# A linear-attention layer with a memory: the start of its first step reordered, and products of zeros put ahead of it

### What is the reference?

```python
def L0_attn_ref(x, Wq, Wk, Wv, Wo, betas):          # x: (2, 2048, 256), after a layer norm
    q, k, v = heads(x @ Wq), heads(x @ Wk), heads(x @ Wv)     # 16 heads of 128, segments of 64 rows
    beta = sigmoid(betas)
    def step(carry, seg):
        mem, z = carry
        qq, kk, vv = seg
        sigma_q, sigma_k = elu(qq) + 1.0, elu(kk) + 1.0
        scores = where(causal_mask, einsum('bhsk,bhtk->bhst', qq, kk) / scale, -inf)
        att_dot = softmax(scores) @ vv
        att_mem = sigma_q @ mem / (sigma_q @ z)
        delta = vv - sigma_k @ mem / (sigma_k @ z)
        mem_new = mem + einsum('bhsk,bhsv->bhkv', sigma_k, delta)
        z_new = z + sigma_k.sum(rows)
        att = beta * att_mem + (1.0 - beta) * att_dot
        return (mem_new, z_new), att.reshape(Bsz, SEG, H * DV) @ Wo
    return scan(step, (0, 1 / DK), segments)
...
x = x + L0_attn_ref(layernorm(x), Wq, Wk, Wv, Wo, betas)
x = x + L0_ffn_ref(layernorm(x), ...)   # 32 experts, top 4 of 2 groups, and a shared expert
```

### What does the change do?

For group 0 the keys' weights are split before the transposed rows are. For the groups 1 to 3 the order of loading and splitting is keys, queries, values in place of keys, values, queries, and group 1's three parts are split at three places (the keys' between `sigma_k` and `sigma_q` of step 0's own group, the others inside step 0) and waited for one by one on TensorE. The first scores are formed ahead of the keys' transposes. TensorE multiplies zeros 28 times before it waits for the rows, and 7 times after the gate's transposes; the products are not read.

```diff
--- before.py
+++ after.py
@@ -96,6 +96,8 @@
     H3 = HG - 1
 
     HB = HG // 2
+
+    IDLE = 28
     WR, WC = 8, 2
 
     MID_FIRST, MID_THEN = 4, 7
@@ -298,7 +300,8 @@
 
     ROWS = [slice(0, SEG), slice(SEG, BLK)]
 
-    FIRST = [1, 2, 0]
+
+    FIRST = [[1, 2, 0]] + [[1, 0, 2]] * (NG - 1)
 
     def chain(kind, j):
 
@@ -324,7 +327,7 @@
     @block.sync
     def _(sp):
         def load_w(g):
-            for m in FIRST:
+            for m in FIRST[g]:
                 if g:
                     sp.wait_ge(w_arrived[m], 16 * g)
                 w = io[("Wq", "Wk", "Wv")[m]].rearrange("(c p) n -> p c n", p=128)
@@ -694,7 +697,7 @@
                       ).then_inc(s["bt_arrived"], 16)
 
         def split_hi(g, i):
-            m = FIRST[i]
+            m = FIRST[g][i]
             act.wait_ge(w_arrived[m], 16 * (g + 1))
             nc.scalar.activation(w_hi[:, g, m, :, :].rearrange("p c n -> p (c n)"),
                                  w_land[:, g, m, :, :].rearrange("p c n -> p (c n)"), ACT.Copy
@@ -772,8 +775,9 @@
                     rows[:, :, seg, g, :], seg_bank[seg][:, :].rearrange("p (a m) -> p a m", m=HG * QR),
                     ACT.Copy).then_inc(s["att_ready"], 1)
 
+        split_hi(0, 0)
         xt_hi_part(1)
-        for i in range(3):
+        for i in range(1, 3):
             split_hi(0, i)
         act.wait_ge(s["bt_arrived"], 16)
         nc.scalar.activation(bt[0], betas, ACT.Exp, scale=-1.0).then_inc(s["bt_exp"], 1)
@@ -784,9 +788,10 @@
                              ).then_inc(s["gwt_ready"], 1)
         for seg in range(2):
             values(0, seg)
+        split_hi(1, 0)
         for h in range(2):
             queries(0, h)
-        for i in range(3):
+        for i in range(1, 3):
             split_hi(1, i)
         for h in range(2):
             key_rows(0, h)
@@ -1165,8 +1170,9 @@
         x_stats(1)
         x_newton(1, 0, NEWTONS)
         x_apply()
+        split_lo(0, 0)
         xt_lo_part(1)
-        for i in range(3):
+        for i in range(1, 3):
             split_lo(0, i)
         dve.wait_ge(s["bt_exp"], 1)
         link = link_on(dve, s["bt_ready"], 0)
@@ -1183,10 +1189,9 @@
         dve.wait_ge(s["zero_ready"], 2)
         for h in range(2):
             sigma_k(0, h)
+        split_lo(1, 0)
         for h in range(2):
             sigma_q(0, h)
-        for i in range(3):
-            split_lo(1, i)
 
         def shared_mul(g, fc):
             dve.wait_ge(s2["sil_ready"], FC * g + fc + 1)
@@ -1231,6 +1236,8 @@
                                         ).then_inc(s["s_max"], 1)
                 delta(n, 0)
 
+                if first and g == 0:
+                    split_lo(1, 1)
                 if g == 1 and not first:
                     x1_newton(blk, 1, 1)
                 if g == 3 and not first:
@@ -1244,6 +1251,8 @@
                     gate_scores(blk)
                 if g == 3 and not first:
                     gate_top(blk)
+                if first and g == 0:
+                    split_lo(1, 2)
                 if last:
                     earliest((1, 1, 0, 0)[g])
                 state_last(n, g, 0)
@@ -1632,6 +1641,10 @@
             nc.tensor.transpose(bank_a[0:B * E, 0:BLK], pick[:, :, :].rearrange("p b e -> p (b e)"),
                                 ident[:, :]).then_inc(s["pickt_mm"], 1)
 
+
+        pe.wait_ge(s["zero_ready"], 1)
+        for _ in range(IDLE):
+            mm(chain_q[0:SEG, 0:SEG], zero[:, 0:SEG], zero[:, 0:SEG], start=True, stop=True)
         pe.wait_ge(s["ident_ready"], 6)
         pe.wait_ge(s["x_normed"], 1)
         x_transposes()
@@ -1640,6 +1653,8 @@
             ins = nc.tensor.transpose(bank_s[:, c * E:(c + 1) * E], gw[:, c * 128:(c + 1) * 128],
                                       ident[0:E, 0:E])
         ins.then_inc(s["gwt_mm"], 1)
+        for _ in range(IDLE // 4):
+            mm(chain_q[0:SEG, 0:SEG], zero[:, 0:SEG], zero[:, 0:SEG], start=True, stop=True)
         pe.wait_ge(s["xt_lo_ready"], 1)
         pe.wait_ge(s["w_lo_done"], 1)
         for h in range(2):
@@ -1651,10 +1666,10 @@
         for h in range(2):
             pe.wait_ge(s["k_sig"], h + 1)
             project_t(h, 0, 0).then_inc(s["q_mm"], 1)
+        pe.wait_ge(s["gwt_ready"], 1)
+        scores(0, True)
         for h in range(2):
             key_transposes(0, h)
-        pe.wait_ge(s["gwt_ready"], 1)
-        scores(0, True)
 
         def shared_half(g, fc, which):
             w, bank_w, done = ((sg, bank_g, "g_mm"), (su, bank_u, "u_mm"))[which]
@@ -1755,7 +1770,7 @@
                     if g == NG - 1:
                         pe.wait_ge(s["xt_lo_ready"], blk + 2)
                     if first and g + 1 < NG:
-                        pe.wait_ge(s["w_lo_done"], 3 * (g + 2))
+                        pe.wait_ge(s["w_lo_done"], 3 * (g + 1) + 1)
                     for h in range(2):
                         pe.wait_ge(s["ksig_ready"], 2 * n + h + 1)
                         project_t(h, gn, 1).then_inc(s["k_mm"], 1)
@@ -1768,6 +1783,8 @@
                     attended_transposes(n - 1)
                 update(n, 0)
                 if nxt:
+                    if first and g + 1 < NG:
+                        pe.wait_ge(s["w_lo_done"], 3 * (g + 1) + 2)
                     for h in range(2):
                         pe.wait_ge(s["k_sig"], 2 * (n + 1) + h + 1)
                         project_t(h, gn, 0).then_inc(s["q_mm"], 1)
@@ -1784,6 +1801,8 @@
                     pe.wait_ge(s["x_normed"], blk + 2)
                     x_transposes()
                 if nxt:
+                    if first and g + 1 < NG:
+                        pe.wait_ge(s["w_lo_done"], 3 * (g + 2))
                     project_v(0, gn)
                 probability_transposes(n)
                 if nxt:
```

### What does the profiler show before the change?

The page is one execution under the profiler, slowest core; times in us unless marked ns, Lnnn a source line. Parts: engine busy times, 40 slices in busy tenths (PEclk is TensorE's granted clock), DMA queues, the critical chain, the costliest instruction groups (busy, mean ns, idle before and its releaser), DMA issues.

```text
span 1661.9 us, 42644 instructions
## 1 busy us (share of the span) xinstructions
PE 1622.4 (98%) x17190; PEld 1417.8 (85%) x17190; DVE 1140.1 (69%) x3509; ACT 884.0 (53%) x1955; POOL 497.8 (30%) x438
## 2 busy tenths in 40 slices
PE   6899999999999999999999999999999999998898
PEld 5798999899998999899998989998999989986555
DVE  6865758586775857585776758575776757588544
ACT  5564646465564646465664646364654646462131
POOL 2332323232332323232333313232333323230361
PEclk9999999999999999999999999999999999999999
DMA  5102121201202121211103021212112021327957
GB/s 184 49 21 78 32 80 33 79 27 54 65 29 78 41 72 34 83 35 55 53 30 89 29 75 30 86 34 69 37 44 75 29 78 28 89 90 220 312 97 215
DMA packets 121780, 122.06 MB, mean 73 GB/s; under 512 B 24032, under 2 KB 101296, under 8 KB 121456
## 3 DMA queue, kind: packets, MB, share of 16 engines
q1 hardware_dynamic: 118224, 113.52, 22.8%
q0 software_dynamic: 3328, 5.81, 1.8%
q10 hardware_dynamic: 32, 0.01, 0.0%
HBM read 94.90 MB, written 24.40 MB: 72 GB/s over the span
## 4 chain that ended last, share of the span: by engine, by line
PE 93%; DVE 5%; issue 1%; ACT 1%; DMA 0%; DVEq 0%; ACTq 0%
PE bank_p L1490 23%; PE bank_v L1608 14%; PE chain_k L1563 6%; PE chain_k L1541 6%; PE bank_a L1498 5%; PE bank_v L1498 5%; PE chain_q L1541 5%; PE bank_s L1511 4%; PE bank_a L1579 3%; PE chain L1541 3%; PE bank_p L1521 3%; PE bank_a L1590 2%; PE bank_v L1590 2%; PE bank_s L1596 2%; PE chain L1563 2%; PE bank_p L1665 1%
## 5 line engine op out<-in xcount | busy, mean ns | idle before, releaser
L592 POOL TENSOR_TENSOR step_place<-step_place 128x512 f32<-128x512 f32 x128 | 166.8, 1304 | 575.4 <-ACT step_place L738 426.5
L760 ACT ACTIVATE step_place<-chain_q,step_place 128x128 f32<-128x128 f32 x384 | 112.9, 367 | 226.0 <-DVE step_place L994 226.0
L1608 PE MATMUL bank_v<-step_place 128*128 128x256 f32 x1024 | 227.0, 383 | 0.7 <-ACT step_place L771 0.7
L1490 PE MATMUL bank_p<-xt_hi,w_hi 128*128 128x256 f32 x1024 | 220.3, 297 | 4.8 <-DVE w_lo L915 3.6
L1608 PEld LDWEIGHTS bank_v<-step_place 128*128 128x128 f32 x1024 | 194.4, 191 | 29.7 <-issue 2.6
L1490 PE MATMUL bank_p<-xt_hi,w_lo 128*128 128x256 f32 x1024 | 206.8, 284 | 0.0
L1490 PE MATMUL bank_p<-xt_lo,w_hi 128*128 128x256 f32 x1024 | 206.6, 283 | 0.0
L629 POOL TENSOR_TENSOR step_place<-step_place 128x512 f32<-128x512 f32 x64 | 69.3, 1083 | 434.1 <-DVE step_place L1258 434.1
L1490 PEld LDWEIGHTS bank_p<-xt_hi,w_hi 128*128 128x128 f32 x1024 | 158.8, 192 | 24.4 <-issue 13.5
L982 DVE SCALAR_TENSOR_TENSOR step_place<-step_place,bank_p 128x512 f32<-128x512 f32 x128 | 87.5, 684 | 109.3 <-ACT bank_p L732 109.2
L1490 PEld LDWEIGHTS bank_p<-xt_hi,w_lo 128*128 128x128 f32 x1024 | 160.2, 193 | 0.0
(11 more groups left out here) (221 smaller groups left out, 3950.0 us busy)
## 6 DMA issues: line engine op xcount, KB each, us to landing
step_place<-in_L_attn_Wo_dram SPq DMA_DIRECT2D x128, 256.0 KB, 2.7
step_place<-beta_all SPq DMA_DIRECT2D x64, 256.0 KB, 3.4
expert_place<-in_L_ffn_w_dram SPq DMA_DIRECT2D x24, 512.0 KB, 7.8
expert_sums<-zero SPq DMA_DIRECT2D x16, 272.0 KB, 4.9
expert_rows<-rows_place SPq DMA_DIRECT2D x15, 288.0 KB, 2.3
step_place<-in_L_attn_x_dram SPq DMA_DIRECT2D x16, 256.0 KB, 4.0
turned<-in_L_attn_x_dram SPq DMA_DIRECT2D x16, 256.0 KB, 3.8
x_rows<-rows_place SPq DMA_DIRECT2D x16, 256.0 KB, 2.8
```

Of the source, the lines that this page charges most:

```text
L592: nc.gpsimd.tensor_tensor(dl[seg][:, :, 0:DK], val[:, seg, :, :], beta_rows[:, :, :], ALU.mult).then_inc(s["vb_ready"], 1)
L760: ins = nc.scalar.activation(to[:, j, :], t[:, at:at + DK], ACT.Copy, scale=rd[:, seg, r:r + 1])
L1490: ins = mm(out, w[:, g, m, c, col], x[:, c, :, :].rearrange("p s t -> p (s t)"), start=i == 0, stop=i == len(parts) - 1)
L1608: ins = mm(bank_v[:, b * D:(b + 1) * D], att[:, b * PIECES + i, :], wo[:, i % WR, :], start=(i == 0 and b == 0), stop=(i == PIECES - 1), s ...
```

### How fast was the old version?

| | before |
|---|---|
| time, median of 3 runs | 1663.28 us (1662.52 to 1663.74) |
| the profiled execution's own time | 1663.68 us |
| its span | 1661.9 us |
| TensorE (PE) busy | 1622.4 us, 98% |
| PE weight loads (PEld) busy | 1417.8 us, 85% |
| VectorE (DVE) busy | 1140.1 us, 69% |
| ScalarE (ACT) busy | 884.0 us, 53% |
| GpSimd (POOL) busy | 497.8 us, 30% |
| the chain that ended last | PE 93%, DVE 5%, issue 1%, ACT 1% |

### What did the forecast say?

VectorE bounds the kernel before the first step, TensorE (98% busy) from there on. Terms 1.2 + 0.9 + 1.6 = 3.7 us, with later VectorE effects an estimated 4 us, gave 1659.3 us, range 1657.9 to 1661.5 us.

### Faster or slower?

The kernel needs nearly the same time, 0.29% less.

| | before | after |
|---|---|---|
| time, median | 1663.22 us (8 runs, 1662.52 to 1663.74) | 1657.96 us (8 runs, 1657.38 to 1659.48) |
| ratio, 95% interval | | 0.9971 (0.9962 to 0.9979) |
| the profiled execution's own time | 1663.68 us | 1659.05 us |
| its span | 1661.9 us | 1657.3 us |

The account below looks back on a forecast made before the run.

Parts of the forecast that it names:

- The first keys' subtraction ahead of the rows' low part: VectorE before the first queries: first subtraction done while rows are transposed, so the chain ends about 1.2 us sooner.
- The scores no longer stand between the last feature map and the numerators: First step, after the last queries' feature map ends at 26.12 us: scores out of the numerators' way, 0.9 us gained.
- Group 1's keys no longer wait 1.62 us for three subtractions: Group 1's keys: their part is done while VectorE otherwise waits, so the wait goes, 1.6 us gained.
- about 0.3 us more is left of the rest: VectorE's deltas about 1 us sooner, against two moved parts of about 1.2 us each; 3.7 us becomes an estimated 4 us.
- The zeros add nothing by themselves: First keys and values on TensorE: zeros may raise its rate, but both end ahead of VectorE's fill either way.
- the way to the other side: TensorE idles some 3 us before queries, then loses some 3 us; VectorE loses 2 us: about 1664.3 us; slower given 0.03.
- What is gained in the first 40 us reaches the end unchanged: From the first step on TensorE sets the time, 98% busy, so its work's early gain carries through to the end.
- its third term: Group 1's keys losing their wait for all three subtractions (4.84 us): 1.6 us of the 3.7 us sum.

### Why was the prediction right, and where it missed?

The measured outcome is 5.26 us by the medians (1663.22 to 1657.96 us); 4.0 us were forecast (1659.3 us, 1657.9 to 1661.5 us). **The main cause is the order of work in the first step, worth 4.31 us**: with the whole change but without any products of zeros, GpSimd's softmax subtraction of step 1 started at 48.06 us, before at 52.37 us. That start is called the mark of a step here. From the mark of step 4 to that of step 63 the kernels before and after take the same to 0.01 us, and behind it to 0.03 us, so what is gained by step 4 reaches the end.

1. *The first keys' subtraction ahead of the rows' low part takes 1.2 us off VectorE's chain to the first queries.* Right in size, but with half of the path unseen. Without any zeros the queries started at 19.52 instead of 20.63 us, 1.11 us sooner; with the change as it is at 19.13 us. The prediction took VectorE as the only limit ahead of them. In the kernel before, TensorE was busy with the values until 20.50 us, 0.13 us ahead of the queries, so a shorter VectorE chain alone could have brought about 0.1 us there (an estimate from these two times). The early subtraction moved both: TensorE's first keys waited for it too, and without zeros they started at 10.50 instead of 12.04 us and the values ended at 18.33 us. That the size held is in this part luck. The 0.39 us beyond that are a gain of the zeros that the prediction did not have: the row transposes took 0.63 instead of 1.09 us behind them, and with 16 more products of zeros ahead of the queries, which then ran at the full rate, the mark of step 1 came at 47.64 us, 0.42 us sooner than without any.
2. *The scores no longer stand between the last feature map and the numerators, 0.9 us.* Right. With the scores alone put back behind the transposes, in the kernel with zeros ahead of the queries, the keys of step 1 came 0.98 us later, counted from the first queries.
3. *Group 1's keys no longer wait 1.62 us for three subtractions, and about 0.3 us more is left of the rest.* Right in kind, too small: with the three parts together again as well, the mark of step 1 came 2.32 us later, counted from the first queries. 1.76 us of that stood at group 1's keys, where 1.62 us were forecast, and 0.56 us arose behind them, where about 0.3 us were; which wait makes up these 0.56 us was not shown. The three subtractions took 4.95 us there, beside two GpSimd products of 3.31 us; taken apart each subtraction took 1.22 us, and the two GpSimd products 2.34 us. The Trainium skill, "SBUF — State Buffer", section "SBUF: two separate sides", says that VectorE's operations with two inputs in that on-chip memory and GpSimd's that read it take one pair of ports in turn; this trace agrees in that both grow where they overlap.
4. *The zeros add nothing by themselves, as keys and values end ahead of VectorE's fill of the memory either way.* This step failed. In the kernel before the values ended at 20.50 us and the fill at 19.54 us, so the reason given does not hold there. In the profiled execution of the changed kernel the zeros let TensorE finish the values at 16.55 us, it idled for 2.58 us ahead of the queries, and the granted clock fell to 0.50 (1.2 GHz) under their first half: pairs at 0.63 us. That cost 1.34 us at the mark of step 1 (48.98 against 47.64 us with 16 more zeros in that idle time, of which 1.13 us were left). The prediction named this only as the way to the other side, with 3 us. Without zeros the mark was 0.92 us better than with them, and the times, 1658.40 and 1657.96 us, can't be told apart.
5. *What is gained in the first 40 us reaches the end unchanged.* This step failed in size. In step 2 TensorE idles for 5 us in both kernels, and the 65 products behind it took 5.35 us before, at a granted clock of 0.50, and 4.30 us after, at 0.64, as the clock came back sooner. From step 1 to step 4 this gave another 1.23 us (65.97 against 64.74 us). It is not the work of the change: with 28 products of zeros in that idle time, the kernel before and the changed one (this with zeros ahead of the queries too) took 63.31 and 63.28 us.

So the profiled gain adds up: 4.31 us of the order, 0.42 us of the transposes behind the zeros, less 1.34 us of the half rate at the queries, plus 1.23 us in step 2: 4.62 us at step 4, and 4.6 us in the span. The three parts of the order, measured one by one, come to 4.41 us (1.11, 0.98 and 2.32 us). Each mark is from one execution, and kernels that are the same up to step 1 differ there by up to 0.40 us, so the terms are good to some tenths. The forecast of 4.0 us was of the order alone and 0.3 us short there, in its third term; the effects of TensorE's clock, which it left out of the sum, are of either sign and nearly cancel in the profiled execution. That they do is luck, and the measured median lies only 0.06 us above the forecast's lower bound.

The Trainium skill, "TensorE: Matmul & The Clock Gate", section "What's actually happening", says that the number of products at the lower clock differs from run to run of the same kernel, since the monitor's phase is not tied to the kernel's start. The traces agree: the same zeros were followed by keys at 0.40 us a pair in the changed kernel's execution, and by first pairs at 0.63 us in that of the kernel with the scores put back, which is the same up to there.

What stays open: the median gain is 0.6 us above that of the two profiled executions. Five of the changed kernel's eight runs lie at 1657.38 to 1657.96 us, and three, with the profiled one, at 1659.05 to 1659.48 us. That would fit the queries at the full rate in the five, but the profile shows one execution of each kernel, so it is not shown; the mean granted clocks on record (0.996 to 0.998 in the five, 0.995 to 0.997 in the three) do not decide it. Nor is it known why the kernel with zeros ahead of the queries, 1.34 us better at its mark, had a median of 1658.72 us: its profiled execution has a mean granted clock of 0.998 and its eight others 0.995 to 0.997, so these are recorded longer at the lower clock, but where is not seen. The first steps need not be the place. From step 4 to step 63 all eight profiled executions take 1370.79 or 1370.80 us, but behind step 63 they take 171.47 us (the kernel with zeros in both idle stretches) to 172.84 us, with stretches at the lower clock there too (10 us at a granted clock of 0.83 in the kernel before, 10 us at 0.66 in the one with the parts together again).

### What carries over to other kernels?

Ahead of a steady loop, look for the engine that the first products wait for, and give it each part of the preparation when its data are there and not when its turn comes in the program; wait for a part, not for the set: here three such moves were worth 4.31 us. Check also when the waiting engine itself comes free: here it did so only 0.13 us ahead of the queries, and the first move paid because it shortened both chains. Filling idle time of TensorE is worth a trial right ahead of work on the critical path: zeros at the start changed no time that could be measured, while zeros also in the two idle stretches (2.6 and 5 us) ahead of critical products took the kernel from 1657.96 to 1655.15 us, with all four of its runs below every run of the changed kernel without them. Its marks show 2.69 us of this by step 4. Neither stretch alone was seen in the time: with the first the changed kernel took 1658.72 us, and with the second the kernel before took 1661.71 us against 1663.18 us. A gain of a few us that does not lie where the change acts can be the length of a stretch at the lower clock, so compare marks step by step before a cause is named.

### What did the runs show of the hardware that was not expected?

- An idle time of 2.58 us was enough for the granted clock to fall to 0.50 under the queries; one of 1.19 us, in the kernel without zeros, was not followed by a fall. The length of one idle time does not decide it alone: with the scores put back, TensorE idled for 0.63 us ahead of the row transposes and 1.08 us ahead of the gate's, and the clock fell to 0.50 at about 10.7 us; in the changed kernel's execution 1.60 and 0.77 us at the same two places were not followed by a fall there.
- The clock column reads 1.00 from the start in the kernel before, while the first keys' pairs take 0.63 us until 17 us and later ones 0.40 us: ahead of the first change that an execution records, the rate is read from the products' durations.
- Three VectorE subtractions beside two GpSimd products took 4.95 and 3.31 us; apart, 1.22 us for one and 2.34 us for the two.
